# Score products by pairs of head quarters, with two 64-row tail products, in new engine orders

### Which function is being tuned?

```python
# x (64, 32, 256), ctx (64, 257, 192), float32; 16 heads of 64
xn = layernorm(layernorm(x)) * g1 + be1
q, (k, v) = xn @ Wq, split(ctx @ Wkv)
dots = einsum("bhnd,bhmd->bhnm", q, k) * 64 ** -0.5
attn = softmax(where(mask, dots, -inf))          # 257 keys
x = x + einsum("bhnm,bhmd->bhnd", attn, v) @ Wo + bo
x = x + self_attention(layernorm(x))             # 16 heads of 16
x = x + feed_forward(layernorm(x))
```

### Which lines change?

The scores of quarters 2h and 2h+1 (h = 0, 1) are now one step, SA or SB. It first makes four products for each quarter, which start with the wait for that quarter's bank. Then it makes the fifth for both: the upper tail of the query (64 rows) with the lower tail of the context, on partitions 0 to 63 for the even quarter and 64 to 127 for the odd one. The lower tail of the query is no longer multiplied with the lower tail of the context. To place the upper tails so, the pair index in the key products and the layout of qk_t change. The waits for the split queries move to SA:0, SB:0, SA:4 and SB:4. All four orders are written anew.

```diff
--- before.py
+++ after.py
@@ -64,33 +64,33 @@
 QK = [("main", 0), ("tail", 0), ("main", 1), ("main", 2), ("tail", 1), ("main", 3)]
 QK_STEPS = (0, 1), (2, 3), (4, 5)
 N_QK = 2 * len(QK_STEPS)
-QK_NEEDED = {0: 2, 1: 4, 2: 6}
+QK_NEEDED = {0: 4, 1: 6}

 PE_ORDER = (
-    "VA XT0 O O O O XT1 D0 J0 G0 J2 O LF CT:0 H0 J1 D1 CT:1 H1 H2 S0:0 I0 S1:0 G1 CT:2 S2:0 S3:0 I1 S0:1 P0:0 S1:1 CT:3 "
-    "P1:0 S2:1 S3:1 I2 S0:2 S1:2 P0:1 S2:2 AC:0 S3:2 P1:1 CT:4 S0:3 VB S1:3 LV P0:2 AC:1 S2:3 S3:3 P1:2 S0:4 F0 CT:5 S1:4 "
-    "S2:4 P0:3 S3:4 AC:2 LP:0 S0:5 P1:3 S1:5 CT:6 P0:4 S2:5 F1 AC:3 LP:1 S3:5 S0:6 P1:4 S1:6 S2:6 F2 CT:7 P0:5 AC:4 S3:6 "
-    "S0:7 P1:5 S1:7 LP:2 S2:7 OM.0 LP:3 P0:6 AC:5 LP:4 P1:6 OT0.0 OT1.0 S3:7 LP:5 P0:7 AC:6 LP:6 P1:7 WO.0 AC:7 LP:7 Z T1.0 "
-    "T0.0 OM.1 OT0.1 KT1.0 QT.0 KT0.0 OT1.1 WO.1 SC0.0 VR.0 SC1.0 Z Z Z Z Z Z Z PT0.0 PT1.0 T0.1 T1.1 PV.0 KT0.1 QT.1 T4.0 "
-    "KT1.1 VR.1 SC0.1 SC1.1 PJ.0 Z Z PT0.1 Z PT1.1 Z PV.1 Z Z T4.1 Z Z T3.0 Z PJ.1 FK.0 Z FR.0 T3.1 FV.0 FK.1 FR.1 Z FV.1").split()
+    "VA XT0 O O O XT1 O D0 J0 G0 J2 O CT:0 LF H0 J1 D1 CT:1 H1 H2 CT:2 I0 SA:0 G1 SB:0 I1 P0:0 SA:1 CT:3 P1:0 SB:1 I2 SA:2 "
+    "P0:1 AC:0 SB:2 P1:1 VB CT:4 SA:3 LV P0:2 AC:1 SB:3 P1:2 CT:5 SA:4 F0 P0:3 SB:4 AC:2 P1:3 LP:0 SA:5 F1 CT:6 P0:4 AC:3 "
+    "LP:1 SB:5 P1:4 F2 SA:6 CT:7 P0:5 SB:6 AC:4 LP:2 SA:7 P1:5 OM.0 LP:3 P0:6 AC:5 P1:6 LP:4 SB:7 OT0.0 OT1.0 P0:7 LP:5 "
+    "AC:6 LP:6 P1:7 WO.0 AC:7 LP:7 T0.0 T1.0 OM.1 OT0.1 OT1.1 KT0.0 KT1.0 QT.0 WO.1 SC0.0 VR.0 SC1.0 Z Z Z Z Z PT0.0 T0.1 "
+    "PT1.0 Z T1.1 PV.0 QT.1 T4.0 KT0.1 KT1.1 VR.1 SC0.1 SC1.1 PJ.0 Z Z PT0.1 PT1.1 Z PV.1 Z Z T4.1 Z Z T3.0 Z PJ.1 FK.0 Z "
+    "FR.0 T3.1 FV.0 FK.1 FR.1 FV.1").split()
 ACT_ORDER = (
-    "VA XT0 XT1 D0 LF G0 CT:0 CU:0 H0 J1 H1 D1 CT:1 H2 H3 H4 H5 I0 I1 CU:1 S0:0 G1 S1:0 S2:0 CT:2 S3:0 I2 P0:0 I3 U0:0 S0:1 "
-    "S1:1 P1:0 S2:1 U1:0 CT:3 S3:1 I4 S0:2 S1:2 I5 P0:1 S2:2 AC:0 U0:1 VB P1:1 U1:1 CT:4 CU:2 P0:2 S3:2 LV S0:3 S1:3 AC:1 "
-    "U0:2 P1:2 S2:3 CU:3 S3:3 U1:2 S0:4 F0 S1:4 CT:5 P0:3 S2:4 S3:4 AC:2 P1:3 U0:3 U1:3 CT:6 S0:5 CU:4 P0:4 S1:5 F1 S2:5 "
-    "U0:4 AC:3 P1:4 U1:4 S3:5 P0:5 S0:6 CT:7 S1:6 F2 S2:6 U0:5 CU:5 S3:6 P1:5 AC:4 CU:6 U1:5 S0:7 S1:7 P0:6 AC:5 U0:6 P1:6 "
-    "U1:6 S2:7 S3:7 OT0.0 P0:7 CU:7 U0:7 AC:6 P1:7 U1:7 AC:7 T0.0 OT0.1 QT.0 VR.0 E0.0 E1.0 PT0.0 PT1.0 T0.1 QT.1 T4.0 VR.1 "
-    "E0.1 E1.1 PT0.1 PT1.1 T4.1 T3.0 XM.0 FK.0 T3.1 XM.1 FR.0 FK.1 FR.1").split()
+    "VA XT0 XT1 D0 G0 CT:0 CU:0 LF H0 H1 J1 D1 CT:1 H2 H3 H4 H5 CU:1 I0 I1 S0:0 S1:0 G1 CT:2 S2:0 S3:0 P0:0 I2 U0:0 I3 S0:1 "
+    "S1:1 P1:0 CT:3 U1:0 S2:1 S3:1 I4 I5 P0:1 S0:2 U0:1 S1:2 AC:0 VB S2:2 P1:1 CT:4 U1:1 S3:2 P0:2 CU:2 S0:3 S1:3 LV U0:2 "
+    "AC:1 S2:3 CT:5 P1:2 S3:3 U1:2 S0:4 S1:4 CU:3 P0:3 S2:4 S3:4 F0 U0:3 P1:3 AC:2 U1:3 CU:4 P0:4 CT:6 S0:5 F1 S1:5 AC:3 "
+    "P1:4 S2:5 U0:4 S3:5 U1:4 S0:6 S1:6 CT:7 S2:6 CU:5 P0:5 F2 U0:5 S3:6 AC:4 P1:5 U1:5 P0:6 S0:7 S1:7 CU:6 U0:6 AC:5 P1:6 "
+    "U1:6 CU:7 S2:7 S3:7 OT0.0 P0:7 U0:7 AC:6 P1:7 U1:7 AC:7 T0.0 OT0.1 QT.0 VR.0 E0.0 E1.0 PT0.0 PT1.0 T0.1 T4.0 QT.1 VR.1 "
+    "E0.1 E1.1 PT0.1 PT1.1 T4.1 T3.0 XM.0 FK.0 T3.1 FR.0 XM.1 FK.1 FR.1").split()
 DVE_ORDER = (
-    "J0 CN J2 CL:0 CT:0 H0 H1 LF H2 H3 CT:1 H4 S0:0 H5 S1:0 I0 S2:0 R0:0 S3:0 I1 R1:0 CT:2 S0:1 S1:1 I2 I3 S2:1 R0:1 S3:1 "
-    "S0:2 CL:1 R1:1 S1:2 I4 S2:2 R0:2 CT:3 I5 S3:2 AC:0 S0:3 S1:3 R1:2 CT:4 CL:2 R0:3 S2:3 S3:3 S0:4 AC:1 S1:4 CL:3 S2:4 MU "
-    "R1:3 S3:4 R0:4 CT:5 LP:0 R1:4 S0:5 AC:2 CT:6 S1:5 S2:5 CL:4 R0:5 LP:1 S3:5 S0:6 AC:3 S1:6 S2:6 R1:5 CT:7 S3:6 R0:6 "
-    "S0:7 R1:6 CL:5 S1:7 LP:2 AC:4 CL:6 LP:3 S2:7 R0:7 AC:5 LP:4 S3:7 LP:5 R1:7 CL:7 OT1.0 AC:6 WO.0 B0.0 B1.0 B2.0 LP:6 "
-    "B3.0 LP:7 T1.0 AC:7 OT1.1 KT1.0 KT0.0 WO.1 B0.1 B1.1 B2.1 SC0.0 SC1.0 B3.1 SM1.0 SM0.0 SG.0 T1.1 SR.0 PV.0 KT0.1 KT1.1 "
-    "SC0.1 SC1.1 PJ.0 SM0.1 SM1.1 C0.0 SG.1 SR.1 C1.0 C2.0 PV.1 C3.0 X3.0 PJ.1 C0.1 C1.1 C2.1 XR.0 C3.1 KA.0 X3.1 XR.1 KA.1 "
-    "FV.0 YO.0 FV.1 YO.1").split()
+    "J0 J2 CT:0 CL:0 CN H0 H1 CT:1 H2 H3 LF H4 H5 S0:0 S1:0 I0 R0:0 S2:0 S3:0 I1 R1:0 CT:2 S0:1 S1:1 I2 I3 R0:1 S2:1 S3:1 "
+    "CT:3 R1:1 CL:1 S0:2 I4 S1:2 I5 R0:2 S2:2 S3:2 AC:0 CT:4 S0:3 R1:2 MU S1:3 R0:3 S2:3 S3:3 CL:2 AC:1 S0:4 R1:3 S1:4 CT:5 "
+    "S2:4 R0:4 S3:4 LP:0 CL:3 AC:2 S0:5 S1:5 CL:4 R1:4 CT:6 LP:1 S2:5 R0:5 S3:5 S0:6 S1:6 AC:3 R1:5 S2:6 S3:6 CT:7 R0:6 "
+    "LP:2 S0:7 R1:6 AC:4 CL:5 LP:3 S1:7 R0:7 LP:4 S2:7 AC:5 S3:7 CL:6 R1:7 LP:5 LP:6 OT1.0 CL:7 AC:6 WO.0 B0.0 B1.0 B2.0 "
+    "B3.0 LP:7 AC:7 T1.0 KT1.0 KT0.0 OT1.1 WO.1 B0.1 SC0.0 B1.1 B2.1 SC1.0 B3.1 SM0.0 SM1.0 SG.0 T1.1 SR.0 PV.0 KT0.1 KT1.1 "
+    "SC0.1 SC1.1 SM0.1 PJ.0 SM1.1 C0.0 SG.1 C1.0 SR.1 C2.0 PV.1 C3.0 X3.0 PJ.1 C0.1 C1.1 C2.1 XR.0 C3.1 KA.0 X3.1 FV.0 XR.1 "
+    "KA.1 YO.0 FV.1 YO.1").split()
 POOL_ORDER = (
-    "CT:1 N0:0 CT:2 N1:0 L0:0 CT:3 N0:1 L1:0 N1:1 N0:2 L0:1 CT:4 L1:1 N1:2 CT:5 N0:3 L0:2 L1:2 N1:3 N0:4 CT:6 N1:4 L0:3 "
-    "L1:3 CT:7 N0:5 L0:4 L1:4 N1:5 N0:6 L0:5 N1:6 L1:5 N0:7 L0:6 L1:6 N1:7 L0:7 XB L1:7 RB.0 RB.1 X1.0 RC.0 X1.1 RC.1").split()
+    "N0:0 CT:1 CT:2 N1:0 L0:0 CT:3 N0:1 L1:0 N1:1 N0:2 L0:1 L1:1 N1:2 CT:4 CT:5 N0:3 L0:2 L1:2 N1:3 CT:6 N0:4 L0:3 L1:3 "
+    "N1:4 N0:5 CT:7 L0:4 L1:4 N1:5 N0:6 L0:5 XB L1:5 N1:6 L0:6 N0:7 L1:6 N1:7 L0:7 L1:7 X1.0 RB.0 RB.1 RC.0 X1.1 RC.1").split()

 N_WARM = 11
 LN_STAGES = 4
@@ -500,7 +500,7 @@
                         for e in range(2):
                             rows = slice(e * DH, e * DH + DH)
                             for c in range(2):
-                                pair = 4 * at + 2 * i + c
+                                pair = 4 * at + 2 * c + i
                                 last = pe.matmul(banks[e][c * 64:c * 64 + 64, cols_of], nwkt[rows, pair, :], qT[rows, pair, token_part(a)],
                                                  start=True, stop=True)
                 last.then_inc(qk_full, 1)
@@ -516,24 +516,28 @@
                                             cx_in[j % NCTX][:, m, k * P:(k + 1) * P], ident[:])
                 last.then_inc(aux_full, 1)

-            def scores(j, t):
-                n = j * NT + t
-                if j % HB == 0 and t in QK_NEEDED:
-                    pe.wait_ge(qk_split, j // HB * N_QK + QK_NEEDED[t])
-                if n == 1:
-                    pe.wait_ge(pre_free, nth_pre("G0"))
-                after(pe, scores_masked, n - 1)
-                if t == 0:
+            def scores(j, half):
+
+                if j % HB == 0:
+                    pe.wait_ge(qk_split, j // HB * N_QK + QK_NEEDED[half])
+                if half == 0:
                     pe.wait_ge(aux_free, AUX_NTH["CT", j])
                     pe.wait_ge(col_ready, j + 1)
-                if n == 0:
+                if j == 0 and half == 0:
                     pe.wait_ge(zeroed, 1)
-                tile = slice(t * P, (t + 1) * P)
+                    pe.wait_ge(pre_free, nth_pre("G0"))
                 c_h, c_l = cT_h[j % 2], cT_l[j % 2]
-                products = [(qk_h, c_h[:, 0]), (qk_h, c_l[:, 0]), (qk_l, c_h[:, 0]), (qk_t, c_h[:, 1]), (qk_t, c_l[:, 1])]
-                for i, (q, c) in enumerate(products):
-                    last = pe.matmul(score[t % 2][:, 0:NK + 1], q[:, j, tile], c, start=(i == 0), stop=(i == len(products) - 1))
-                last.then_inc(scores_done, 1)
+                for t in (2 * half, 2 * half + 1):
+                    after(pe, scores_masked, j * NT + t - 1)
+                    tile = slice(t * P, (t + 1) * P)
+                    products = [(qk_h, c_h[:, 0]), (qk_h, c_l[:, 0]), (qk_l, c_h[:, 0]), (qk_t, c_h[:, 1])]
+                    for i, (q, c) in enumerate(products):
+                        pe.matmul(score[t % 2][:, 0:NK + 1], q[:, j, tile], c, start=(i == 0), stop=False)
+                for t in (2 * half, 2 * half + 1):
+
+                    rows = slice(t % 2 * TAIL, t % 2 * TAIL + TAIL)
+                    pe.matmul(score[t % 2][:, 0:NK + 1], qk_t[rows, j, t * P:(t + 1) * P], c_l[rows, 1], start=False,
+                              stop=True).then_inc(scores_done, 1)

             def prob_transposes(j, half):
                 n = 2 * j + half
@@ -552,7 +556,7 @@
                 after(pe, acm_copied, j)
                 after(pe, act_copied, j)
                 if j == 0:
-                    pe.wait_ge(qk_split, N_QK + QK_NEEDED[1])
+                    pe.wait_ge(qk_split, N_QK + QK_NEEDED[0])
                 pe.wait_ge(c_lower, j + 1)
                 pe.wait_ge(prob_upper, 2 * j + 2)
                 c = c_hl[j % 2]
@@ -745,8 +749,8 @@
                     last_row_values()
                 elif name in ("F0", "F1", "F2"):
                     ffn_transposes(int(name[1]))
-                elif name in ("S0", "S1", "S2", "S3"):
-                    scores(of, int(name[1]))
+                elif name in ("SA", "SB"):
+                    scores(of, "AB".index(name[1]))
                 elif name in ("P0", "P1"):
                     prob_transposes(of, int(name[1]))
                 elif name == "AC":
@@ -769,9 +773,9 @@
```

(5 more changed lines are left out.)

### What does the profiler show before the change?

How to read it: one execution, slowest core, us unless ns; L and a number is a source line. 1 busy time by engine, 2 the same in 40 slices (tenths; PEclk the granted TensorE clock), 3 DMA queues, 4 the chain that set the end, 5 groups by cost and what they waited for, 6 DMA issues and landing times.

```text
span 127.0 us, 3139 instructions; the slowest of 8 cores (124.3 to 127.0 us)
## 1 busy us (share of the span) xinstructions
PE 118.7 (93%) x1146; PEld 103.2 (81%) x1146; DVE 81.8 (64%) x232; ACT 83.8 (66%) x222; POOL 51.7 (41%) x98
## 2 busy tenths in 40 slices
PE   5996699999999999999899999999999999999990
PEld 5996578799988879989698978888898779679880
DVE  6542557899949716985745895644806778985542
ACT  0451277999999999999999975982520084743520
POOL 6330001004696549879395873977100030030100
PEclk9999999999999999999999999999999999999999
DMA  3888899889973000150000000000000000000002
GB/s 82 175 97 198 273 210 183 163 234 334 356 204 87 3 0 5 33 142 0 0 0 3 8 0 0 0 0 0 5 0 0 5 0 5 0 5 0 0 0 83
DMA packets 9538, 9.19 MB, mean 72 GB/s; under 512 B 2938, under 2 KB 8116, under 8 KB 9524
## 3 DMA queue, kind: packets, MB, share of 16 engines
q1 hardware_dynamic: 9260, 8.96, 28.0%
q10 hardware_dynamic: 200, 0.04, 0.3%
q0 software_dynamic: 64, 0.01, 0.0%
HBM read 8.70 MB, written 0.26 MB: 71 GB/s over the span
## 4 chain that ended last, share of the span: by engine, by line
PE 60%; ACT 9%; DMA 8%; DVE 6%; POOL 5%; SPq 5%; issue 3%; ACTq 0%; DVEq 0%
PE score L535 9%; DMA acm<-in_L_xattn_Wkv 8%; PE probT L546 4%; ACT pr L835 4%; PE score L606 3%; PE ac_tail L646 3%; PE probT L455 3%; PE post L646 3%; POOL pr L372 3%; PE probT L717 2%; PE ac_main L565 2%; POOL prT_l L382 2%; PE ac_tail L566 2%; SPq L309 2%; PE ac_main L560 2%
## 5 line engine op out<-in xcount | busy, mean ns | idle before, releaser
L372 POOL TENSOR_SCALAR pr<-pr,rsum,poison 128x257 f32<-128x257 f32 x32 | 18.1, 575 | 15.9 <-DVE rsum L1049 15.9
L382 POOL TENSOR_TENSOR prT_l<-prT,prT_h 128x512 fp32r<-128x512 f32 x16 | 20.8, 1301 | 4.4 <-ACT prT_h L849 4.3
L1043 DVE CUSTOM_DVE_ANT_0 sm<-score,mbias 128x257 f32<-128x257 f32 x32 | 13.3, 420 | 10.0 <-ACT pr L835 6.8
L835 ACT ACTIVATE pr<-sm,nmx 128x257 f32<-128x257 f32 x32 | 16.1, 506 | 0.2 <-DVE nmx L1043 0.2
L398 POOL TENSOR_TENSOR lw<-lw,minus_half 128x1 f32<-128x1 f32 x6 | 3.4, 559 | 28.1 <-DVE lw L979 28.0
L535 PE MATMUL score<-cT_h,qk_h 128*128 128x258 f32 x32 | 11.0, 343 | 0.0
L849 ACT ACTIVATE prT_h<-prT 128x512 fp32r<-128x512 f32 x16 | 9.9, 628 | 0.6 <-PE ac_tail L566 0.5
L841 ACT ACTIVATE prT<-probT 128x512 f32<-128x512 f32 x16 | 9.5, 597 | 1.1 <-PE probT L546 0.9
L546 PE MATMUL probT<-ident,pr 128*128 128x128 f32 x64 | 9.8, 275 | 0.0
L535 PE MATMUL score<-cT_h,qk_t 128*128 128x258 f32 x32 | 9.1, 284 | 0.0
L535 PE MATMUL score<-cT_l,qk_h 128*128 128x258 f32 x32 | 9.1, 283 | 0.0
(11 more groups left out here) (286 smaller groups left out, 344.2 us busy)
## 6 DMA issues: line engine op xcount, KB each, us to landing
cx_in<-in_ctx SPq DMA_DIRECT2D x8, 192.0 KB, 5.2
wq<-in_L_xattn_Wq SPq DMA_DIRECT2D x2, 512.0 KB, 8.7
wo<-in_L_xattn_Wo SPq DMA_DIRECT2D x1, 1024.0 KB, 10.0
wqkv<-in_L_attn_W_qkv SPq DMA_DIRECT2D x1, 768.0 KB, 10.2
acm<-in_L_xattn_Wkv SPq DMA_DIRECT2D x2, 256.0 KB, 9.9
cx_in<-in_ctx SPq DMA_DIRECT2D x8, 64.0 KB, 6.5
wvn<-in_L_xattn_Wkv SPq DMA_DIRECT2D x1, 512.0 KB, 7.6
wvt<-in_L_xattn_Wkv SPq DMA_DIRECT2D x2, 256.0 KB, 10.0
```

The costliest lines, as they stand in the source:

```text
L372: last = pool.tensor_scalar(p, p, rsum[:, j % 2, t:t + 1], poison[:, 0:1], ALU.mult, ALU.mult)
L382: pool.tensor_tensor(prT_l[:, :, cut], prT[:, :, cut], prT_h[:, :, cut], ALU.subtract).then_inc(prob_lower, 1)
L835: act.activation(pr[j % 2][:, t, :], sm[:, t % 2, :], ACT.Exp, bias=nmx[:, j % 2, t:t + 1], scale=-1.0, accum_out=ssum[:, j % 2, t:t + 1]) ...
L1043: dve.tensor_tensor_reduce(sm[:, t % 2, :], score[t % 2][:, 0:NK], mbias[:], DH ** -0.5, BIG, ALU.add, ALU.min, nmx[:, j % 2, t:t + 1]).th ...
```

### How long did it take before?

| | us |
|---|---|
| time, median of 3 runs | 129.1 (127.81 to 130.09) |
| the profiled execution's own time | 128.83 |
| its span (slowest core; cores 124.3 to 127.0) | 127.0 |
| TensorE busy | 118.7 (93%) |
| ScalarE, VectorE, GpSimd busy | 83.8, 81.8, 51.7 |
| 50 to 60 us: TensorE, ScalarE, VectorE, GpSimd busy | 10.00, 9.88, 7.00, 8.52 |
| 80 to 90 us: the same | 10.00, 6.05, 5.58, 7.61 |
| 110 to 127 us: the same | 13.78, 5.96, 9.65, 1.82 |

### What was expected?

TensorE and ScalarE together were taken to bound the context loop. From 129.1 us, plus 0.5 us lost on TensorE, less 0.5 us from the new orders, came about 129 us; predicted 128.9 us, 126.6 to 131.4 us in 8 of 10 cases.

### Did it help?

The changed kernel takes 132.55 us (median of 4 runs, 131.74 to 134.16), the kernel before beside it 128.45 us (127.61 to 130.09). In some executions cores of a die run longer at a lower granted clock; the ratios here compare executions without that, and of the kernel before with only the new late orders too few of them are left for a ratio.

A forecast was written before the change was run, and what follows sets the result against it.

The forecast's parts named there:

- TensorE and ScalarE bound the loop together: Context loop, 50 to 60 us: TensorE busy for 10.00 us and ScalarE for 9.88 us, the chain of waits changing between them.
- the two short products overlap: Tail products of each pair: starting 0.01 us apart, they cost one slot in place of two, saving 1.9 us at most.
- The price of the change of shape: Around the 16 pairs: 0.10 us lost at each change, 1.6 us going in, perhaps as much again coming back.
- the middle case: TensorE in the loop: 0.5 us worse, between 0.3 us better and 1.3 us worse.
- the restart of the next group hides half of the way back: Behind each pair: a restart is paid already before each group, so the way back counts half, 0.8 us.
- the late hand-over of the first quarter: Score banks fill together, two maskings queue on VectorE: 0.2 us in each of 16 pairs, 132.3 us; slower overall 0.21.
- the new orders give 0.5 us back: Last stages: four of the 19 products whose result nobody reads go, giving 0.5 us back.

### Why was the prediction wrong?

The prediction was 128.9 us, no difference; the kernel took 132.55 us, 1.032 times the time before. The main cause is the pair of 64-row products that the change makes of the last products of each two quarters (a quarter is the scores of 4 heads of one sequence): TensorE is full in the context loop, and around each of the 16 pairs the array changes from 128-row products to 64-row ones and back. With the two last products of each pair as full 128-row products and nothing else changed, the kernel took 129.37 us, 1.0133 times the time before, and the context loop 61.9 in place of 64.8 us.

- **That TensorE and ScalarE bound the loop together: right of TensorE.** With a single 64-row product in each of the 32 quarters of the kernel before, its products lost 9.6 us and the loop grew by 8.5 us, from 64.0 to 72.5 us. The other 1.1 us were made up elsewhere, most of it in waits of TensorE that were there before. That ScalarE's work bounds the loop as well, no run shows.
- **That the two short products overlap: right.** A pair holds the array for 0.32 us, a single one for 0.31 us.
- **The price of the change of shape: the step that failed, by its size.** The prediction took 0.10 us for each change going in, and half of that coming out, and set against it a saving of 0.12 us: 0.5 us lost in the middle case and 1.3 us at most. The traces show a toll on every side: 0.09 us on the product ahead of the pair, 0.20 us more on the pair itself, which follows the change in and precedes the change back, and more on the first product behind it (a transpose 0.17 in place of 0.11 us, a product of 512 columns 0.33 in place of 0.23 us). Where full products stand on both sides this is 0.35 us or more, against 0.12 us saved; where the next work has another shape already, it is less. Start by start, with the saving taken off, the 16 pairs lost 3.1 us, and the loop 2.9 us. What was left out is that each change is paid twice: the last product before it is held, and the first product after it is held too. This could have been read from the key products of the kernel before, of which the prediction looked only at the gap ahead of the change, from 22.34 to 22.55 us. The first 64-row product of the new shape, at 22.55 us, is followed in its bank after 0.22 us, and the later ones after 0.11 us:

```profile
22.77 0.27 PE L497 MATMUL pre<-qT,nwk 64*128 64x128 f32 x1
...
22.88 0.27 PE L497 MATMUL pre<-qT,nwk 64*128 64x128 f32 x1
```

The key products of the changed kernel show the parts one by one:

```profile
30.06 0.28 PE L535 MATMUL score<-cT_h,qk_t 128*128 128x258 f32 x1
30.27 0.39 PE L539 MATMUL score<-cT_l,qk_t 64*128 64x258 f32 x2
30.49 0.27 PE L497 MATMUL pre<-qT,nwk 64*128 64x128 f32 x1
30.50 0.27 PE L497 MATMUL post<-qT,nwk 64*128 64x128 f32 x1
30.60 0.27 PE L497 MATMUL pre<-qT,nwk 64*128 64x128 f32 x1
```

Here 64-row products of the same shape come behind the pair, and the pair takes 0.22 us (30.27 to 30.49) in place of 0.32 us. So 0.10 us is paid ahead of the change back, 0.10 us by the pair as the first after the change in, and 0.09 us ahead of that change (30.06 to 30.27 in place of 0.12). The Trainium skill, TensorEngine Tiling (Array Packing), Key Properties, says: "Changing tiling mode (not just tile) drains the TensorE". The trace agrees, with the 0.21 us in place of 0.12 us ahead of each change.

- **That the restart of the next group hides half of the way back: wrong.** The pair itself is longer by the full 0.10 us whenever another shape follows, and the first full product behind it takes 0.03 to 0.10 us more than without a pair.
- **That the late hand-over of the first quarter is a risk of 3 us: too large.** In the paired step the first quarter's last product starts 0.5 to 0.6 us later. With full products and the new orders, the context loop took 61.9 us with the two last products of a pair together and 61.3 us with whole quarters one after the other, on all cores; the kernels took 129.37 and 128.47 us, 1.0133 and 1.0057 times the time before, whose intervals overlap. So it is about 0.6 us, and no run parts the late hand-over from the order of the products itself. This rival was priced at 132.3 us, and that the kernel took nearly as much is chance: most of the loss came another way.
- **That the new orders give 0.5 us back: wrong.** Up to the weighing of the last sequence they are neutral, 85.1 us both in the kernel before and with the new orders alone (full products, quarter after quarter). Behind it they cost 0.9 us: that stretch takes 40.7 to 41.0 us in all kernels that have them and 39.8 to 40.0 us in all that don't, on all cores, and with only the old late orders put back the changed kernel took 130.86 us, 1.024 times the time before. The 0.5 us were expected of four products whose result nobody reads; two of them filled a wait for ScalarE, which now stands there open (from the first product nobody reads in that place to the transposes behind, 1.83 us before and 1.82 us now). Two new stops of TensorE, of 0.54 and 0.56 us, came with the new late orders.

So there are 2.9 us for the short tails, 0.6 us for making the last products of both quarters together, and 0.9 us for the late orders, 4.4 us in all. The median spans of the cores over all executions that the ratios compare say the same: 129.5 us for the changed kernel, 126.6 us with full tails, 126.0 us with the new orders alone, and 125.2 us before. In the profiled executions the difference is 5.0 us; the other 0.6 us lies in the loading of the weights ahead of the first score, which varies by as much. That the two stops of the late orders, at the product with the output weights and at the scores of the self-attention's second half, make up their 0.9 us was read from the timelines and not tried one by one.

### What carries over to other kernels?

Count the overlap of two half-height products against the whole toll of leaving the full shape and coming back, product by product from the starts in the timeline: here about 0.35 us against 0.12 us saved for each pair of 258 columns, so by these two numbers an estimate is that three such pairs in a row between two changes break even and four gain; a pair put beside work that has the 64-row shape already pays less. When an order is laid out anew, measure it by itself and by stretches, since a gain and a loss in different stretches look like nothing in the total.

### What did the runs show of the hardware?

- A change of tile shape is charged on both sides: the product ahead of it took 0.21 in place of 0.12 us, and the first 64-row pair after it 0.10 us more than the 0.12 us from one full product's start to the next; on the way back, the pair took another 0.10 us, and the first transpose behind it 0.17 in place of 0.11 us. Two products of 64 rows in the two halves of the array took the time of one (0.32 us for two, 0.31 us for one, changes included). The Trainium skill, TensorE: Matmul & The Clock Gate, Part 3, gives about 4 ns between the starts of such products. The trace agrees: in the changed kernel the two of a pair start 2 to 4 ns apart, and the key products about 7 ns.
- The loss on a full TensorE came through almost whole, 8.5 us in the loop for 9.6 us counted start by start, although ScalarE was busy for 9.88 of 10 us in parts of the same loop. The rest was made up for the most part in TensorE's own waits, which fell from some 0.9 to 0.1 us.
